# Handing the low halves of some odd heads from VectorE to GpSimd, with a program order of its own per layer on four engines

### What does this kernel compute?

```python
def attend(q, k, v, mask):              # per graph and head, 256 x 256
    s = where(mask, q @ k.T * 64 ** -0.5, very_negative)
    return softmax(s) @ v

def layer0(x):                          # mask = adj | eye
    h = (x - mean) * rsqrt(var + 1e-5) * gamma + beta
    q, k, v = split(h @ w_qkv.T, 3)     # 8 heads
    return attend(q, k, v, adj | eye) @ w_out.T + b_out

def layer1(x):                          # mask = adj, 4 heads
    return attend(x @ Wq, x @ Wk, x @ Wv, adj) @ Wo + bo

x = layernorm(x + layer0(x))
x = layernorm(x + layer1(x))
```

### What was edited?

GpSimd makes the low half of the odd head for pairs 1 and 3 of the first layer and for pair 0 of the second, with the same subtraction on the same tiles and the same semaphores; VectorE keeps pairs 0 and 2, and 1. GpSimd, ScalarE and VectorE get an iteration() with one order per layer: the masks, the bias addition, the attention splits, the norms and the statistics stand at other places in their lists. TensorE and SyncE keep their lists. No arithmetic is added or dropped.

```diff
--- before.py
+++ after.py
@@ -50,6 +50,7 @@
 ALL = 2 * GRAPHS
 FIRST_J, LAST_J = -3, ALL + 2
 PEEL = 4
+POOL_ODD = ((1, 3), (0,))
 
 
 class Layer:
@@ -639,6 +640,14 @@
                     pool.wait_ge(x_normed, g.n)
                 normaliser(x_norm, g.n + 1)
 
+            def odd_low(g, p):
+
+                if not g.live or p not in POOL_ODD[g.layer.index]:
+                    return
+                pool.wait_ge(odd_hi_done, g.pair(p) + 1)
+                nc.gpsimd.tensor_tensor(prob_split[p % 2][:, 1], prob[p % 2][1][:, :, :], prob_split[p % 2][:, 0],
+                                        ALU.subtract).then_inc(odd_lo_done[p % 2], 1)
+
             def masks(it):
 
                 g = Graph(it, 1)
@@ -676,29 +685,31 @@
                                         wide(weights[g.layer.index].bias), ALU.add).then_inc(res_ready, 1)
 
             def iteration(it):
-
                 last, after_next = Graph(it, -1), Graph(it, 2)
                 if it.layer is LAYER0:
+                    split_attention(last, 0)
                     input_statistics(after_next)
-                    split_attention(last, 0)
                     if after_next.live and after_next.layer is LAYER0:
                         affine(after_next)
-                    finish_statistics(Graph(it, -2))
+                    odd_low(Graph(it, 0), 1)
+                    finish_statistics(finished_graph(it))
                     split_input(after_next)
+                    masks(it)
                     split_attention(last, 1)
+                    add_bias(last)
+                    odd_low(Graph(it, 0), 3)
+                else:
                     masks(it)
-                    add_bias(last)
-                else:
+                    if Graph(it, -2).layer is LAYER1:
+                        split_attention(Graph(it, -2), 0)
                     if last.layer is LAYER0:
                         split_attention(last, 0)
-                    if Graph(it, -2).layer is LAYER1:
-                        split_attention(Graph(it, -2), 0)
                     split_input(after_next)
+                    odd_low(Graph(it, 0), 0)
                     finish_statistics(finished_graph(it))
-                    masks(it)
-                    add_bias(last)
                     if last.layer is LAYER0:
                         split_attention(last, 1)
+                    add_bias(last)
 
             over_graphs(pool, iteration)
 
@@ -811,32 +822,13 @@
                     e = apply_norm(x_norm, normed, x_in[g.par], t)
                 e.then_inc(x_normed, 1)
 
-            def split_attentions(it, p):
-                last, older = Graph(it, -1), Graph(it, -2)
-                if it.layer is LAYER0 and p in (0, 2):
-                    split_attention(last, p // 2)
-                if it.layer is LAYER1 and p == 0 and last.layer is LAYER0:
-                    split_attention(last, 0)
-                if it.layer is LAYER1 and p == 0 and older.layer is LAYER1:
-                    split_attention(older, 0)
-
-            def norms_and_splits(it, p):
-                if it.layer is LAYER0:
-                    if p == 0:
-                        norm_input(Graph(it, 2))
-                    if p == 1:
-                        split_input(Graph(it, 2))
-                    if p == 2:
-                        finish_output(finished_graph(it), (0,))
-                    if p == 3:
-                        finish_output(finished_graph(it), (1,))
-                else:
-                    if p == 0:
-                        split_input(Graph(it, 2))
-                    if p == 1:
-                        finish_output(finished_graph(it), (0, 1))
-                        if Graph(it, -1).layer is LAYER0:
-                            split_attention(Graph(it, -1), 1)
+            def split_attentions(it, half):
+                if Graph(it, -1).layer is LAYER0:
+                    split_attention(Graph(it, -1), half)
+                if half == 0 and Graph(it, -2).layer is LAYER1:
+                    split_attention(Graph(it, -2), 0)
+
+            def split_weights(it, p):
                 for loaded, count, stage, hi, _ in pieces_after(it, p):
                     act.wait_ge(loaded, count)
                     nc.scalar.activation(hi, stage, ACT.Copy, scale=WSCALE).then_inc(weights_hi, 1)
@@ -847,16 +839,46 @@
                         high_part(c)
 
             def iteration(it):
-                for p in range(it.layer.pairs):
-                    now, before = (Graph(it, 0), p), pairs_back(it, p, 1)
-                    high_parts(it, 2 * p - 1)
-                    split_attentions(it, p)
-                    even_high(*before)
-                    exponentials(*now, 0)
-                    exponentials(*now, 1)
-                    high_parts(it, 2 * p)
-                    odd_high(*now)
-                    norms_and_splits(it, p)
+                last = Graph(it, -1)
+                if it.layer is LAYER0:
+                    for p in range(it.layer.pairs):
+                        now, before = (Graph(it, 0), p), pairs_back(it, p, 1)
+                        if p == 0:
+                            split_attention(last, 0)
+                        split_weights(it, p)
+                        if p == 3:
+                            finish_output(finished_graph(it), (0,))
+                        if p == 2:
+                            split_input(Graph(it, 2))
+                        high_parts(it, 2 * p - 1)
+                        if p == 1:
+                            norm_input(Graph(it, 2))
+                        even_high(*before)
+                        exponentials(*now, 0)
+                        exponentials(*now, 1)
+                        high_parts(it, 2 * p)
+                        odd_high(*now)
+                        if p == 2:
+                            split_attention(last, 1)
+                        if p == 3:
+                            finish_output(finished_graph(it), (1,))
+                else:
+                    for p in range(it.layer.pairs):
+                        now, before = (Graph(it, 0), p), pairs_back(it, p, 1)
+                        if p == 0:
+                            split_attentions(it, 0)
+                        high_parts(it, 2 * p - 1)
+                        even_high(*before)
+                        exponentials(*now, 0)
+                        if p == 0:
+                            split_input(Graph(it, 2))
+                        exponentials(*now, 1)
+                        high_parts(it, 2 * p)
+                        if p == 1:
+                            split_attentions(it, 1)
+                        odd_high(*now)
+                        if p == 1:
+                            finish_output(finished_graph(it), (0, 1))
 
             over_graphs(act, iteration)
 
@@ -946,7 +968,7 @@
 
             def odd_low(g, p):
 
-                if not g.live:
+                if not g.live or p in POOL_ODD[g.layer.index]:
                     return
                 dve.wait_ge(odd_hi_done, g.pair(p) + 1)
                 nc.vector.tensor_tensor(prob_split[p % 2][:, 1], prob[p % 2][1][:, :, :], prob_split[p % 2][:, 0],
@@ -992,20 +1014,33 @@
                                         ALU.mult).then_inc(attn_done, 1)
 
             def iteration(it):
-                for p in range(it.layer.pairs):
-                    now, before, older = (Graph(it, 0), p), pairs_back(it, p, 1), pairs_back(it, p, 2)
-                    low_parts(it, 2 * p - 2)
-                    odd_low(*before)
-                    output_statistics(it, 2 * p - 2)
-                    mask_pair(*now)
-                    low_parts(it, 2 * p - 1)
-                    invert_sums(*older)
-                    even_low(*before)
-                    output_statistics(it, 2 * p - 1)
-                    normalise_pair(*older)
-                    if it.layer is LAYER0 and p == (0 if it.fixed and it.j == FIRST_J else 2):
-                        input_statistics(Graph(it, 3))
-                    split_weights(it, p)
+                if it.layer is LAYER0:
+                    for p in range(it.layer.pairs):
+                        now, before, older = (Graph(it, 0), p), pairs_back(it, p, 1), pairs_back(it, p, 2)
+                        low_parts(it, 2 * p - 2)
+                        output_statistics(it, 2 * p - 2)
+                        odd_low(*before)
+                        mask_pair(*now)
+                        low_parts(it, 2 * p - 1)
+                        invert_sums(*older)
+                        even_low(*before)
+                        split_weights(it, p)
+                        if p == (0 if it.fixed and it.j == FIRST_J else 2):
+                            input_statistics(Graph(it, 3))
+                        output_statistics(it, 2 * p - 1)
+                        normalise_pair(*older)
+                else:
+                    for p in range(it.layer.pairs):
```

(10 more changed lines are left out.)

### What does the profiler show before the change?

How to read it: one execution, slowest core, us unless ns; L and a number is a source line. 1 busy time by engine, 2 the same in 40 slices (tenths; PEclk the granted TensorE clock), 3 DMA queues, 4 the chain that set the end, 5 groups by cost and what they waited for, 6 DMA issues and landing times. The chain is left out here.

```text
span 1023.5 us, 36791 instructions
## 1 busy us (share of the span) xinstructions
PE 926.8 (91%) x11904; PEld 714.1 (70%) x11904; DVE 951.3 (93%) x3048; ACT 846.0 (83%) x1801; POOL 637.9 (62%) x779
## 2 busy tenths in 40 slices
PE   1799999999999999999999999998888888888884
PEld 1567777777767777777777777777677677677663
DVE  3799999999999999999999999899999999999994
ACT  3789889898898888988888888787887887887883
POOL 5456756756765665675675674556666666666754
PEclk9999999999999999999999999999999999999997
DMA  7366776666566666666666677887777777777874
GB/s 190 66 128 141 137 140 143 129 140 145 126 144 141 133 137 140 134 136 141 143 130 144 140 135 138 161 162 173 178 172 170 172 178 170 169 178 173 166 160 107
DMA packets 434230, 151.22 MB, mean 148 GB/s; under 512 B 392448, under 2 KB 421632, under 8 KB 434176
## 3 DMA queue, kind: packets, MB, share of 16 engines
q1 hardware_dynamic: 434176, 150.53, 68.9%
HBM read 24.64 MB, written 8.39 MB: 32 GB/s over the span
## 5 line engine op out<-in xcount | busy, mean ns | idle before, releaser
L785 ACT ACTIVATE prob<-score_ps,low_max 128x256 f32<-128x256 f32 x768 | 307.3, 470 | 60.3 <-DVE low_max L966 60.2
L966 DVE CUSTOM_DVE_ANT_0 score_ps<-score_ps,mask 128x256 f32<-128x256 f32 x768 | 302.0, 454 | 25.6 <-PE score_ps L1093 21.2
L1019 PE MATMUL work_ps<-hT,w_hi 128*128 128x256 f16 x1536 | 262.9, 274 | 31.3 <-DMA hT<-h_split 22.6
L1019 PE MATMUL work_ps<-hT,w_lo 128*128 128x256 f16 x768 | 210.5, 274 | 0.0
L1019 PEld LDWEIGHTS work_ps<-hT,w_hi 128*128 128x128 f16 x1536 | 139.9, 98 | 57.3 <-issue 22.7
L764 ACT ACTIVATE probT_hi<-probT_ps 128x512 f16<-128x512 f32 x192 | 114.5, 597 | 74.6 <-PE probT_ps L1108 68.8
L952 DVE TENSOR_TENSOR prob_split<-prob,prob_split 128x512 f16<-128x512 f32 x192 | 173.4, 903 | 2.9 <-ACT prob_split L773 2.9
L1019 PE MATMUL work_ps<-wo_hi,attnT 128*128 128x256 f16 x768 | 143.3, 275 | 30.8 <-DVE qk_lo L886 25.9
L1019 PE MATMUL work_ps<-w_hi,hT 128*128 128x512 f16 (+1 forms) x512 | 134.1, 326 | 16.0 <-DVE qk_lo L886 16.0
L631 POOL TENSOR_TENSOR attn_split<-attn,attn_split 128x512 f16<-128x512 f32 x96 | 112.5, 1172 | 45.2 <-ACT attn_split L755 45.2
L886 DVE SCALAR_TENSOR_TENSOR qk_lo<-work_ps,qk_hi 128x512 f16<-128x512 f32 x192 | 130.2, 678 | 5.0 <-ACT qk_hi L720 4.8
(11 more groups left out here) (64 smaller groups left out, 2526.5 us busy)
## 6 DMA issues: line engine op xcount, KB each, us to landing
x_in<-in_x SPq DMA_DIRECT2D x32, 256.0 KB, 2.9
x_res<-in_x SPq DMA_DIRECT2D x32, 256.0 KB, 2.8
mid<-y_out SPq DMA_DIRECT2D x32, 256.0 KB, 2.6
x_in<-mid SPq DMA_DIRECT2D x32, 256.0 KB, 2.4
x_res<-mid SPq DMA_DIRECT2D x32, 256.0 KB, 2.5
out<-y_out SPq DMA_DIRECT2D x32, 256.0 KB, 2.2
adj_in<-in_adj SPq DMA_DIRECT2D x64, 64.0 KB, 2.3
oddT<-prob_split SPq DMA_TRANSPOSE x192, 3.2
```

The lines of the kernel that those rows point to most:

```text
L785: e = nc.scalar.activation(prob[p % 2][b][:, qt, :], score_ps[p % 2][b][:, qt * NODES:(qt + 1) * NODES], ACT.Exp, bias=low_max[:, p % 2, b ...
L966: e = nc.vector.tensor_tensor_reduce(sc, sc, mask[g.par][:, qt, :], -SCALE, BIG, ALU.add, ALU.min, low_max[:, p % 2, b, qt:qt + 1])
L1019: m = nc.tensor.matmul(dst, a, b, start=n == 0, stop=n == len(mms) - 1)
```

### How fast was the old version?

| what | value |
|---|---|
| time, median of three runs | 1025.73 us (1025.48 to 1025.85) |
| time of the profiled execution | 1025.29 us |
| its span in the profile | 1023.5 us |
| TensorE busy | 926.8 us, 91% |
| VectorE busy | 951.3 us, 93% |
| ScalarE busy | 846.0 us, 83% |
| GpSimd busy | 637.9 us, 62% |
| granted TensorE clock | 0.993 |

### Faster or slower?

The edit saved 3.3% of the run time.

The kernel after takes 991.4 us (median of 4, 989.97 to 993.56), beside 1025.61 us of the kernel before: a ratio of 0.9672, 95% interval 0.965 to 0.9693. That is 34 us less, inside the range and 2.4 us above the figure given. Where the time came from is not where the sum had put it.

The account below looks back on a forecast made before the run. It took VectorE to bound the second layer, with TensorE next, and TensorE to be the fuller engine in the first. From 1025.7 us it subtracted 29 us (second layer) and 8 us (first) for 989 us, range 974 to 1006.

Parts of the forecast that it names:

- VectorE bounds the second layer: Second layer: VectorE, working 119.62 of 120 us against TensorE's 106.00, sets the 10.9 us per iteration.
- TensorE takes over at about 9.6 us per graph: Second layer: with VectorE's work down to 9.4 us, TensorE's floor of about 9.6 us limits; 10.0 us per iteration taken.
- The long subtraction: L952 on VectorE: 1445 ns in the second layer against 679 ns in the first, read as a hold-up by GpSimd's SBUF work.
- The gain of 29 us: Second layer: one of two subtractions per graph leaves VectorE, gaining 0.9 us times 32 iterations, 29 us.
- The first layer gains 8 us: First layer: TensorE wins back 0.5 us of idling per iteration, 16 us over 32, of which half is kept.
- GpSimd has room: Both layers: GpSimd pays about 1.2 us per moved subtraction, rising from 78.46 and 79.14 to about 93 of 120 us.
- The named danger: First layer: GpSimd collisions add 0.8 us to each staying subtraction, oddT and layer norm late; near 1035 us; slower 0.09.

### Why was the prediction right in its total and wrong in its parts?

The main cause of the measured 34 us is the second layer's new orders on GpSimd and ScalarE, which end a collision of two engines. In the kernel before, VectorE's subtraction for an odd head took 1445 ns on average there, because GpSimd's bias addition or its input subtraction was running when it began (at all 22 in the stretch from 700 to 820 us); each time VectorE finished 0.55 us after GpSimd did. With these two engines' second-layer orders changed alone, and every low half left on VectorE, the kernel took 996.26 us and the subtraction 681 ns; with the old orders and the two GpSimd operations cut to two columns it took 996.36 us and again 681 ns. They gain 27.8 and 28.8 us in the second layer, of the 34.4 us that the whole change gains there. Which of the two engines' orders it takes was not run apart.

The prediction said, point by point:

- VectorE bounds the second layer (119.62 of 120 us busy), and TensorE takes over at about 9.6 us per graph. Right: TensorE is busy 118.03 of 120 us after, its matmuls' waits for VectorE are gone from the stretch, and averaged over 16 graphs of this layer one takes 9.8 us instead of 11.0. (VectorE's share of 9.4 us was written as 10.9 - 1.4, which is 9.5; 9.4 comes out of the unrounded figures.) From the last store of the first layer to the end the kernel needs 302.4 us instead of 336.8.
- The long subtraction is VectorE held up by GpSimd. Right, and shown by the two runs just named. The Trainium skill, page SBUF — State Buffer, section Who interferes with whom, has it that a VectorE instruction with two SBUF inputs contends with a GpSimd instruction that reads SBUF. For GpSimd's float32 additions and subtractions the traces agree (1.61 and 1.29 us instead of 0.68). For its mask operation, which reads uint8 and takes 1.93 us, they agree in its first part alone: a subtraction that began 0.05 us after it took 1.12 us, and one that began 0.49 us after it or later kept its 0.67 to 0.69 us.
- The gain of 29 us comes from taking one subtraction of 1.4 us off VectorE. This is the step that failed, although the figure came out close. With the three low halves moved and every old order kept, the second layer gained 8.5 us and the kernel took 1013.8 us. The moved subtraction then stood behind one that waits for ScalarE (28.8 of 120 us) and ahead of the mask, and VectorE waited 10.6 us of 120 for the masks. The sum assumed that removing work from a full engine shortens the period by that work; it left out that the engine taking the work feeds the first one, in the order of its list. It also counted the hold-up only in the subtraction that left, not in the one that stayed, which fell from 1445 to 702 ns. With all new orders and nothing moved the second layer kept 27.5 us; the move on top gave 6.9 us, until TensorE was the limit.
- The first layer gains 8 us, half of what TensorE idles. Wrong in sign: its last store came 2.7 us later (689.4 us, where four kernels with this layer's old lists had 684.3 to 686.8). TensorE waits there once per graph, for the low part that VectorE writes after pair 3's masks, and the subtraction ahead of those masks is pair 2's; the change moved those of pairs 1 and 3. The new orders alone, with nothing moved, made this layer 14.0 us slower: in that trace GpSimd's affine select holds pair 2's subtraction up (0.96 us instead of 0.68), and TensorE's wait per graph grew from 0.44 to 0.86 us. That the collision is the whole reason for the longer wait is not shown. The moves gave 11.3 us back and left a wait of 0.70 us. With pair 2 moved instead of pair 1 the kernel took 984.11 us, the wait of the matmuls was gone, and the first layer ended 10.1 us sooner: a gain was to be had, but not from these pairs.
- GpSimd has room. In busy time, yes: 90.62 and 95.91 of 120 us, near the 93 given. In the second layer that room was of little use with the old lists (8.5 us).
- The named danger, that GpSimd collides with VectorE in the first layer too, did come, at a fraction of its price: the mean of VectorE's subtraction rose from 679 to 748 ns, not by 0.8 us. It came with the new orders and not with the load: with the same low halves moved and the old orders kept, the mean in this layer stayed at 681 ns.

The total, 989 us against 991.4 us, owes its closeness to two errors of opposite sign: the second layer gave 5.4 us more than the 29 us forecast (34.4 us) and the first 10.7 us less (a loss of 2.7 us against a gain of 8 us); the sum of the span parts is 31.7 us where 37 us was forecast. The medians differ by 34 us, as the profiled execution of the kernel after was the longest of its four (993.56 us). That the two errors cancel in part is luck.

### What carries over to other kernels?

When an operation is much longer in one stage than in another with the same shape, look at what the neighbouring engine runs beside it before moving it away: an order in which they don't meet may give most of the gain for nothing. Before work is moved off a full engine, find the one instance that stands ahead of the wait that ends last, since moving another may buy little; and look at what the engine that takes the work delivers to the first one: whatever stands behind the new work in its list can come later, even if that engine has idle time ahead of it.

### What did the runs show of the hardware?

VectorE's subtraction of two SBUF operands (128x512, float32 minus float16) took 0.67 to 0.69 us alone. When it began while GpSimd ran a float32 addition, subtraction or affine select of that size, it ended 0.54 to 0.55 us after GpSimd's operation, whatever its start (1.61, 1.29 and 0.96 us). The affine select has a single input, so two inputs on GpSimd are not needed for it.

GpSimd's mask operation (one uint8 input, float32 output, 1.93 us) held VectorE up only in its first part. In the traces of four kernels 32 subtractions began 0.03 to 0.38 us after a mask operation; they took 0.78 to 1.13 us, and all ended 1.15 to 1.17 us after its start, long before its end. Those that began 0.49 us after it or later took 0.67 to 0.69 us. If the rule of 0.55 us holds here too, the hold ends some 0.6 us after the operation's start, which is an estimate. Why it ends so early stays open: no run changed the operation's type alone.

The hold-up goes both ways. GpSimd's attention subtraction took 1.59 us instead of 1.16 when VectorE had begun first, and its mask operation 2.37 us instead of 1.93 when VectorE had begun 0.1 us ahead of it. In the kernel before, at the change of layers:

```profile
649.22 2.37 POOL L650 TENSOR_SCALAR mask<-adj_in 128x512 f32<-128x512 uint8 x1
...
649.12 0.68 DVE L952 TENSOR_TENSOR prob_split<-prob,prob_split 128x512 f16<-128x512 f32 x1
```

VectorE's subtraction that reads one operand from PSUM, probT_ps, kept its time: 658 ns on average before and 665 after.
